# Two feed-forward layers computed only for each token's two chosen experts, from lists sorted on chip

## What was changed

Every token still gets its gate values, but its normalized row is written twice to DRAM, with its gate and its index, into a list for each of its two experts. The place in the list is a running count by matmuls with a triangle of ones. When all tokens are in the lists, they are read back in 23 blocks of 512 rows (16 would do if each list were a multiple of 512; each of the 8 experts can add a part block, the blocks that no list fills read spare rows). A block loads its rows and the split weights of its expert by an address read from a table on chip, turns the rows, computes 4 chunks, turns the result back, multiplies it by the gates and scatters it by the index to a DRAM tensor with two rows a token. There the two rows of a token are read back and added to the residual. The first layer is done for all sequences, then the attention of all, with the routing of a sequence's second layer in the attention of the next one, then the second layer for all. The weights are split into records in DRAM at the start. Attention's arithmetic is as before, without a loop instruction and with its preparation between its own steps.

```diff
+ROWS = 512
+BLOCKS = 2 * TOKENS // ROWS + EXPERTS - 1
+REGION = TOKENS + ROWS
+SPARE = EXPERTS * REGION
+ROW = D + 4
+GATE_AT, INDEX_AT = D, D + 1
+NOWHERE = 1 << 20
+RECORD = 4 * F + 8
...
-FFN_CHUNKS = EXPERTS * CHUNKS
 LAG = 3
+FFN_CHUNKS = BLOCKS * CHUNKS
+
+BATCHES = {0: [(0, 1), (2, 3), (4, 5), (6, 7)], 1: [(s,) for s in range(SEQS)]}
...
+        wbuf = [sb(f"wbuf{k}", [P, RECORD], F32R) for k in range(2)]
+        zin = [sb(f"zin{k}", [P, TILES, ROW]) for k in range(3)]
...
         @block.sync
...
+            def pads(f):
+                sp.wait_ge(table_ready, f + 1)
+                for e in range(EXPERTS):
+                    at = sp.value_load(table[f][0:1, 2 * BLOCKS + e:2 * BLOCKS + e + 1], min_val=0, max_val=SPARE - ROWS)
+                    sp.dma_start(sorted_rows[f][bass.ds(at, ROWS)].rearrange("(i p) c -> p i c", p=P), pad[:])\
+                        .then_inc(padded[f], 16)
...
+            def load_block(f, b):
+                n = BLOCKS * f + b
+                at = sp.value_load(table[f][0:1, b:b + 1], min_val=0, max_val=SPARE)
+                e = sp.value_load(table[f][0:1, BLOCKS + b:BLOCKS + b + 1], min_val=0, max_val=EXPERTS - 1)
+                wait(sp, yrow_ready, n - 2)
+                if n >= 3:
+                    sp.wait_ge(y_sent[(n - 3) % 2], 16 * TILES * ((n - 3) // 2 + 1))
+                sp.dma_start(zin[n % 3][:], sorted_rows[f][bass.ds(at, ROWS)].rearrange("(i p) c -> p i c", p=P))\
+                    .then_inc(zin_loaded[n % 3], 16)
+                wait(sp, y_ready, n - 1)
+                sp.dma_start(wbuf[n % 2][:].bitcast(F32), records[bass.ds(e, 1)].rearrange("a p c -> (a p) c"))\
+                    .then_inc(w_loaded[n % 2], 16)
...
+            def ffn(f):
+                pads(f)
+                for n in range(routed(f, len(BATCHES[f]) - 2), routed(f, len(BATCHES[f]))):
+                    sp.wait_ge(scattered[n % 2], scattered_after(n))
+                sp.wait_ge(padded[f], 16 * EXPERTS)
+                if f == 0:
+                    sp.wait_ge(spare_padded, 32)
+                    for k in range(2):
+                        sp.wait_ge(rec_stored[k], 16 * EXPERTS)
+                for b in range(BLOCKS):
+                    load_block(f, b)
+                n = BLOCKS * (f + 1)
+                for k in range(2):
+                    sp.wait_ge(y_sent[k], 16 * TILES * ((n + 1 - k) // 2))
...
         @block.gpsimd
...
+            def scatter(f, b):
+                n = routed(f, b)
+                t0, t = tiles_of(f, b)
+                pool.wait_ge(placed, n + 1)
+                pool.wait_ge(z_copied, n + 1)
+                for i in range(t):
+                    for k in range(2):
+                        where = place[n % 2][:, k, i:i + 1].bitcast(U32)
+                        pool.indirect_dma_start(sorted_rows[f], bass.IndirectOffsetOnAxis(ap=where, axis=0),
+                                                zrow[k][:, t0 + i, :], None).then_inc(scattered[n % 2], 16)
...
+            def send(f, b):
+                n = BLOCKS * f + b
+                pool.wait_ge(yrow_ready, n + 1)
+                for i in range(TILES):
+                    where = zin[n % 3][:, i, INDEX_AT:INDEX_AT + 1].bitcast(U32)
+                    pool.indirect_dma_start(parts[f], bass.IndirectOffsetOnAxis(ap=where, axis=0), yrow[:, n % 2, i, :], None,
+                                            bounds_check=2 * TOKENS - 1, oob_is_err=False).then_inc(y_sent[n % 2], 16)
+
+            def add_parts(f, s):
+                src = xall[:, TILES * s:TILES * (s + 1)]
+                pool.wait_ge(y_loaded[s % 2], 16 * (SEQS // 2 * f + s // 2 + 1))
+                link(pool.tensor_tensor(src, src, ybuf[:, s % 2, :, 0], ALU.add))
+                pool.tensor_tensor(src, src, ybuf[:, s % 2, :, 1], ALU.add).then_inc(x1_ready if f == 0 else out_ready, 1)
...
         @block.scalar
...
+            def split_z(n):
+                act.wait_ge(zt_full, n + 1)
+                wait(act, up_done, CHUNKS * (n - 1))
+                act.activation(z_hi[:, n % 2], psum[:, ZT_BANK], ACT.Copy).then_inc(z_hi_ready, 1)
+            def gelu(m):
+                n, c = m // CHUNKS, m % CHUNKS
+                act.wait_ge(up_done, m + 1)
+                bias = wbuf[n % 2][:, 4 * F + c:4 * F + c + 1].bitcast(F32)
+                bank = psum[:, UP_BANK + m % 3]
+                wait(act, split_done, m - CHUNKS + 1)
+                if c % 2:
+                    wait(act, down_done, m - CHUNKS + 1)
+                    act.activation(h_hi[:, c], bank, ACT.Gelu_apprx_tanh, bias=bias)
+                act.activation(h[:, c], bank, ACT.Gelu_apprx_tanh, bias=bias).then_inc(gelu_done, 1)
+
+            def take_y(n):
+                act.wait_ge(down_done, CHUNKS * (n + 1))
+                wait(act, yt_full, n - 1)
+                bias = wbuf[n % 2][:, 4 * F + CHUNKS:4 * F + CHUNKS + 1].bitcast(F32)
+                act.activation(y_s[:, n % 2], psum[:, Y_BANK + n % 2], ACT.Identity, bias=bias).then_inc(y_ready, 1)
...
         @block.vector
...
+            def split_h(m):
+                c = m % CHUNKS
+                dve.wait_ge(gelu_done, m + 1)
+                wait(dve, down_done, m - CHUNKS + 1)
+                if c % 2 == 0:
+                    link(dve.tensor_copy(h_hi[:, c], h[:, c]))
+                dve.tensor_tensor(h_lo[:, c], h[:, c], h_hi[:, c].bitcast(F32), ALU.subtract).then_inc(split_done, 1)
+            def make_rows(n):
+                dve.wait_ge(yt_full, n + 1)
+                if n >= 2:
+                    dve.wait_ge(y_sent[n % 2], 16 * TILES * (n // 2))
+                gates = zin[n % 3][:, :, GATE_AT:GATE_AT + 1].broadcast_to([P, TILES, D])
+                dve.tensor_tensor(yrow[:, n % 2], psum[:, YT_BANK].rearrange("p (i d) -> p i d", i=TILES), gates, ALU.mult)\
+                   .then_inc(yrow_ready, 1)
+
...
         @block.tensor
...
+            def count_before(f, b):
+                t = tiles_of(f, b)[1]
+                use_misc("prefix", f, b)
+                pe.wait_ge(chosen_ready, routed(f, b) + 1)
+                o = psum[:, MISC_BANK, 0:t * EXPERTS].rearrange("p (i e) -> p i e", i=t)
+                mm(o, tri16[:], both16[:, 0:t], start=True, stop=False)
+                for lag in range(1, t):
+                    mm(o[:, lag:t], ones16[:], both16[:, 0:t - lag], start=False, stop=False)
+                mm(o, ones16[:], chosen[f][:, b, None, :].broadcast_to([P, t, EXPERTS]), start=False, stop=True)\
+                    .then_inc(misc_full, 1)
+
...
+            def turn_in(n):
+                pe.wait_ge(zin_loaded[n % 3], 16 * (n // 3 + 1))
+                wait(pe, z_lo_ready, n)
+                for i in range(TILES):
+                    ins = nc.tensor.transpose(psum[:, ZT_BANK, i * P:(i + 1) * P], zin[n % 3][:, i, 0:D], ident[:])
+                ins.then_inc(zt_full, 1)
...
+            def up(m):
+                n, c = m // CHUNKS, m % CHUNKS
                 if c == 0:
+                    pe.wait_ge(w_loaded[n % 2], 16 * (n // 2 + 1))
+                    pe.wait_ge(z_hi_ready, n + 1)
+                    pe.wait_ge(z_lo_ready, n + 1)
+                wait(pe, gelu_done, m - 2)
+                w, o = wbuf[n % 2], psum[:, UP_BANK + m % 3]
+                hi, lo = w[:, c * P:(c + 1) * P], w[:, F + c * P:F + (c + 1) * P]
+                mm(o, hi, z_hi[:, n % 2], start=True, stop=False)
+                mm(o, hi, z_lo[:, n % 2], start=False, stop=False)
+                mm(o, lo, z_hi[:, n % 2], start=False, stop=True).then_inc(up_done, 1)
+
...
+            def down(m):
+                n, c = m // CHUNKS, m % CHUNKS
+                pe.wait_ge(split_done, m + 1)
+                if c == 0:
+                    wait(pe, y_ready, n - 1)
+                w, o = wbuf[n % 2], psum[:, Y_BANK + n % 2]
+                hi, lo = w[:, 2 * F + c * P:2 * F + (c + 1) * P], w[:, 3 * F + c * P:3 * F + (c + 1) * P]
+                mm(o, hi, h_hi[:, c], start=(c == 0), stop=False)
+                mm(o, hi, h_lo[:, c], start=False, stop=False)
+                mm(o, lo, h_hi[:, c], start=False, stop=(c == CHUNKS - 1)).then_inc(down_done, 1)
...
+            def turn_out(n):
+                pe.wait_ge(y_ready, n + 1)
+                wait(pe, yrow_ready, n)
+                for i in range(TILES):
+                    ins = nc.tensor.transpose(psum[:, YT_BANK, i * P:(i + 1) * P], y_s[:, n % 2, i * P:(i + 1) * P], ident[:])
+                ins.then_inc(yt_full, 1)
...
+            def ffn(f):
+                first, last = FFN_CHUNKS * f, FFN_CHUNKS * (f + 1)
+                turn_in(BLOCKS * f)
+                for m in range(first, last):
+                    n, c = m // CHUNKS, m % CHUNKS
+                    up(m)
+                    if m >= first + LAG:
+                        down(m - LAG)
+                    if c == 0 and n + 1 < BLOCKS * (f + 1):
+                        turn_in(n + 1)
```

(337 more changed lines are left out.)

1361 lines of the change are left out of this document (522 added, 839 removed).

## What the kernel has to compute

```python
x = x + 0.5 * _L0_ffn_ref(_layernorm(x), gamma, beta, Wg, W1, b1, W2, b2)
x = x + _L0_attn_ref(_layernorm(x), wq, wk, wv, wo)
x = x + 0.5 * _L0_ffn_ref(_layernorm(x), gamma, beta, Wg, W1, b1, W2, b2)

# _L0_ffn_ref
residual = x
xn = (x - mu) / jnp.sqrt(var + 1e-05) * gamma + beta
combine, idx = _top2_gate(xn, Wg)          # the two largest of 8 gates, made to sum to 1
gates = jnp.einsum('bns,bnse->ebn', combine, jax.nn.one_hot(idx, n_expert))
def body(acc, params):                     # once for each expert
    w1, b1e, w2, b2e, g = params
    h = jax.nn.gelu(jnp.einsum('bnd,df->bnf', xn, w1) + b1e, approximate=True)
    y = jnp.einsum('bnf,fd->bnd', h, w2) + b2e
    return (acc + g[..., None] * y, None)
return residual + out
```

## The kernel as it stood

| what | before |
|---|---|
| median of 3 runs | 1389.59 us |
| profiled execution, span | 1392.0 us |
| TensorE matmul busy | 1298.3 us (93%), 6850 instructions |
| TensorE weight load busy | 891.9 us (64%) |
| VectorE busy | 1022.6 us (73%) |
| ScalarE busy | 867.1 us (62%) |
| GpSimd busy | 320.5 us (23%) |
| chain that ended last: matmuls | 82% of the span |
| DMA | 10.69 MB, mean 8 GB/s |

### One profiled run, no edit

One profiled execution on the slowest core, in us unless ns is written; L12 is line 12 of the kernel. 1 busy time (PEld: TensorE's weight loads), 2 busy tenths in 40 slices (PEclk: granted clock), 3 DMA queues, 4 the chain that ended last, 5 costly groups with the idle time before them and its releaser, 6 DMA issues.

```text
span 1392.0 us, 23959 instructions
## 1 busy us (share of the span) xinstructions
PE 1298.3 (93%) x6850; PEld 891.9 (64%) x6881; DVE 1022.6 (73%) x2310; ACT 867.1 (62%) x1402; POOL 320.5 (23%) x278
## 2 busy tenths in 40 slices
PE   5959999999999999999999999999999999999788
PEld 3735677656775577656776567765676657766465
DVE  6847597866887678875878668786688767877355
ACT  4824677547775577646676577754777557765455
POOL 2211052111421132220521205221242114121112
PEclk9969999999999999999999999999999999999889
DMA  4000000000000000000000000000000000000000
GB/s 127 24 0 8 1 1 1 1 18 1 1 1 6 14 1 1 1 10 9 1 1 1 18 1 1 1 1 18 1 1 1 10 2 1 1 1 9 1 0 8
DMA packets 15391, 10.69 MB, mean 8 GB/s; under 512 B 1218, under 2 KB 14196, under 8 KB 15236
## 3 DMA queue, kind: packets, MB, share of 16 engines
q1 hardware_dynamic: 14084, 8.49, 2.2%
q10 hardware_dynamic: 1152, 0.38, 0.1%
HBM read 6.76 MB, written 2.10 MB: 6 GB/s over the span
## 4 chain that ended last, share of the span: by engine, by line
PE 82%; DVE 10%; issue 4%; POOL 1%; ACT 1%; another core or an unknown queue 0%; DVEq 0%; DMA 0%; POOLq 0%; ACTq 0%
PE psum L1095 10%; PE psum L1071 8%; PE psum L1097 8%; PE psum L1073 8%; PE psum L1072 8%; PE psum L1096 8%; PE psum L1153 6%; PE psum L1038 6%; PE psum L1182 5%; PE psum L1194 5%; PE psum L1087 4%; PE psum L1154 2%; PE psum L1185 2%; DVE negmax L891 2%; DVE aug L878 1%
## 5 line engine op out<-in xcount | busy, mean ns | idle before, releaser
L558 ACT ACTIVATE h<-psum,smallT 128x512 f32<-128x512 f32 x512 | 349.2, 684 | 51.6 <-PE psum L1073 32.8
L798 DVE TENSOR_TENSOR h_lo<-h,h_hi 128x512 fp32r<-128x512 f32 x512 | 354.6, 721 | 0.9 <-ACT h L558 0.6
L557 ACT ACTIVATE h_hi<-psum,smallT 128x512 fp32r<-128x512 f32 x256 | 176.1, 688 | 187.0 <-PE psum L1073 183.1
L891 DVE TENSOR_REDUCE negmax<-psum 128x1 f32<-128x384 f32 (+3 forms) x352 | 217.6, 637 | 77.1 <-PE psum L1154 66.4
L595 ACT ACTIVATE probs<-psum 128x1024 f32<-128x1024 f32 (+3 forms) x256 | 175.4, 704 | 157.7 <-PE psum L1185 155.7
L787 DVE CAST h_hi<-h 128x512 fp32r<-128x512 f32 x256 | 128.9, 504 | 164.5 <-ACT h L558 164.5
L450 POOL TENSOR_TENSOR acc<-acc,part 128x512 f32<-128x512 f32 x96 | 135.2, 1408 | 455.8 <-DVE part L808 455.8
L1095 PE MATMUL psum<-h_hi,w_hi 128*128 128x512 f32 x512 | 224.6, 439 | 6.4 <-DVE h_lo L798 6.2
L1071 PE MATMUL psum<-xn_hi,w_hi 128*128 128x512 f32 x512 | 217.5, 425 | 5.8 <-DVE w_lo L675 3.5
L1073 PE MATMUL psum<-xn_hi,w_lo 128*128 128x512 f32 x512 | 204.7, 400 | 0.0
L1072 PE MATMUL psum<-xn_lo,w_hi 128*128 128x512 f32 x512 | 203.8, 398 | 0.0
(11 more groups left out here) (127 smaller groups left out, 1627.0 us busy)
## 6 DMA issues: line engine op xcount, KB each, us to landing
probs<-L_ffn_W SPq DMA_DIRECT2D x16, 256.0 KB, 3.3
x_in<-L_attn_x SPq DMA_DIRECT2D x8, 256.0 KB, 3.4
out<-x_out SPq DMA_DIRECT2D x8, 256.0 KB, 3.0
ident<-table_identity ACTq DMA_DIRECT2D x1, 64.0 KB
mask_f<-table_mask ACTq DMA_DIRECT2D x1, 64.0 KB
mask_f<-table_mask_turned ACTq DMA_DIRECT2D x1, 64.0 KB
wqkv<-L_attn_wq ACTq DMA_DIRECT2D x1, 64.0 KB
pick_f<-table_pick SPq DMA_DIRECT2D x1, 64.0 KB
```

What stands on the lines that cost most here:

```text
L557: act.activation(h_hi[:, c], psum[:, up_bank(m)], ACT.Gelu_apprx_tanh, bias=bias)
L558: act.activation(h[:, c], psum[:, up_bank(m)], ACT.Gelu_apprx_tanh, bias=bias)\
L798: dve.tensor_tensor(h_lo[:, c], h[:, c], h_hi[:, c].bitcast(F32), ALU.subtract)\
L891: dve.tensor_reduce(negmax[:, tile, h0:h0 + len(heads)], src, AX_X, ALU.max, negate=True)\
```

## Measured

Slower: a run takes 19.3% more time than it did.

The changed kernel takes 1660.38 us (median of 4 runs, 1656.72 to 1664.61), the kernel before 1392.34 us beside it. The ratio is 1.193, with a 95% interval of 1.186 to 1.200: 268 us slower.

The account below looks back on a forecast made before the run. The prediction took the kernel before as bound by TensorE almost throughout. Removing 465 us of chunks leaves 925 us; 505 us added, mostly weight stalls, gives 1430 us, predicted as 1435 us, range 1300 to 1600 us.

Parts of the forecast that it names:

- The chunks removed: Feed-forward on TensorE: of 512 chunks at about 1.43 us each, 184 remain, 265 us; 465 us leave the path.
- The wait for weights: Each block: a 1.05 MB record takes 6 to 7 us, some 2 us hidden; stall 5.5 us, 250 us for 46 blocks.
- The step that failed: Added time in the blocks: weights are the largest term, their buffer free only after the block two before gives its result.
- The clock: TensorE's falling clock during the weight stall, counted within the 5.5 us a block and given no size of its own.
- everything outside the blocks: 660 us kept besides feed-forward, plus start 75 us, way into attention 35, routing before second layer 55, last additions 45.
- The start: Kernel start: writing weight records and 64 scatters from GpSimd, assumed 1 to 1.5 us each, adds 75 us.
- the way into attention: Between the first layer and attention, which no longer overlap: adds 35 us.
- the end: Last additions, 16 at 1.4 us on GpSimd behind their loads: adds 45 us.
- The way from the last scores to the second layer: The last sequence's routing between attention and the second layer: adds 55 us.
- The other side: In the blocks: fast records leave only 2 us of stall, saving 160 us, about 1275 us; faster by over 2% had 0.34.

## Afterwards

### Why the prediction was wrong

The forecast was 1435 us, with a range of 1300 to 1600 us; the kernel took 1660.38 us. The direction, slower than before, was the likeliest of three and came true; the size did not.

**The main cause.** The kernel is slower although it computes 184 chunks in place of 512, because a block takes 17.9 us (two layers of 411 us for 23 blocks each) where its computing takes 6.5. Of the 11.4 us between, TensorE stands idle for 8.1 us (186 of the 411 us of a layer), nearly all of it in waits for transfers that start too late; in the other 3.3 us its matmuls run longer than they do without waits, at a granted clock of 0.72 in place of 1.00. The rows of the next block may be asked for only when the four scatters of the block three before have landed, and the weights only when the block two before has given its result. With five row buffers alone the kernel took 1423.29 us. With five row buffers and three weight buffers, and all the work still done, the kernel took 1162.09 us, 498 us less than the changed kernel and 0.835 of the kernel before.

**The chunks removed.** The forecast put 1.43 us on a chunk and took 465 us off the path. That held: where neither transfer held it up, a block of four chunks, with its rows turned in and its result turned out, took 6.5 us with TensorE fully busy, against the 5.7 + 1 us of the forecast.

**The wait for weights.** The forecast named a stall of 5.5 us a block behind a record that lands after 6 to 7 us and hides behind 2 us of work. This wait exists and its size was near: a record landed after 4.8 us and TensorE waited 4.0 us for it in the block whose timeline was read. The kernel with five row buffers, in which this is the only wait for a transfer left in each block, took 1423.29 us at 12.9 us a block, against 12.2 us in the forecast. The 1435 us were in effect the time of that kernel, which was not the one predicted. The Trainium skill, in "DMA: Bandwidth & Descriptors", section "Anatomy of one DMA — SWDGE (gpsimd) path", fits a transfer as about 2.0 us plus its bytes at 436 GB/s; for 1.05 MB that would be an estimate of 4.4 us. The fit is for transfers issued from GpSimd and these are issued from SyncE, but the trace's 4.8 us is near it.

**The step that failed** is the sentence that called the weights the largest term and let each block wait for them alone. It put 5.5 us a block, 250 us in all, where the blocks lost 11.4 us each, 523 us in all. It never followed the row buffers. A block's index lies in its row buffer and is read by the scatters, so the buffer is held by the last engine of the pipeline. From the start of a result's turn to the landing of the next rows it is 2.1 us of turn and copy, 7.1 us for four scatters and their landing, and 2.8 us of load, 12 us; then 7.2 us of TensorE work follow until the next result is turned out. This ring, the chain of steps that leads from one load back to the next, is 19.15 us long in the block whose timeline was read, and the ring of the weights, 12.9 us where it stood alone, runs inside it. Taking the weight loads away therefore saved 18 us, and five row buffers saved 237 us. The scatters had been priced at 1 to 1.5 us each, which is right (1.29 us apart), but only for the start of the kernel, where they were in the sum; in the blocks they were not.

**The clock.** The forecast folded a falling clock into the stall. The granted clock was 0.72 in the layers, a mean of its two levels of 1.2 and 2.4 GHz: most matmuls behind a wait ran at the lower one, and it was 1.00 in a stretch without such waits. Held at 0.98 by added matmuls the kernel took 1599.21 us, so that the clock is worth about 61 us (give or take 15, by the spread of the runs), net of what those matmuls cost; the two waits were still there. "TensorE: Matmul & The Clock Gate" of the Trainium skill, section "HAM oscillation — how this bites in real kernels", describes the same picture, waits for DMA between short bursts that each begin at the low clock; the trace agrees, with up matmuls 0.42 us apart right after a wait and 0.23 us apart later in the same block. It is not so behind every wait: after the next one for weights, at 476.5 us, the first two were 0.33 and 0.24 us apart before the spacing became 0.42 us.

**The rest.** The forecast gave everything outside the blocks 870 us (660 us kept, 210 us added), and the trace has 836 us. The sum hides errors that cancel. The start takes 151 us until the first rows are asked for, where 75 us were forecast on top of the 18 us before the first up matmul of the kernel before; the way into attention takes 63 us instead of 35, the end 59 instead of 45. The way from the last scores to the second layer takes 39 us instead of 55, and attention took 524 us for eight sequences, where the 660 us leave 642 after the first 18; no run shows why it took 118 us less. Of the 228 us by which the profiled span passes the sum of 1430, the blocks make +262 and the rest -34.

**The other side.** The strongest way to a faster kernel was that records land fast enough to leave 2 us of stall, for 1275 us. The records did land faster than estimated, in 4.8 us, but their landing time was not what held the block: with the later weight loads left out altogether the kernel still took 1642.68 us.

### What to carry to other kernels

For every buffer of a pipeline, write down which instruction is the last to read it, and follow the ring from there to the next load and back: a few bytes of index that the last stage reads can hold a whole buffer, and cost a transfer each way. Two rings that run side by side hide each other, so that removing the shorter one shows next to nothing (18 us here), removing the longer one shows only the difference (237 us), and removing both shows the price (515 us). Before a load is made smaller, ask when it may start: with five row buffers in place, a third weight buffer recovered all but 16 us of what leaving the weight loads out recovered.

### What the runs showed of the hardware

- A scatter of 128 rows of 512 bytes kept GpSimd for 0.99 us in the mean, the starts of two in a row lie 1.29 us apart in the changed kernel, and the median from issue to landing is 2.2 us. Four for a block take 4.9 us of GpSimd, close to the 6.5 us of a block without waits.
- Loads of 1.05 MB landed after a median of 4.8 us in the changed kernel, and after 5.3 us with five row and three weight buffers, when all transfers together ran at 222 GB/s; TensorE was still busy for 93.49 of 100 us.
- Taking 44 weight loads out (46 MB) changed the kernel by 18 us of 1660, and 16 us of 1162 part the kernel with five row and three weight buffers from the one with five row buffers that leaves those loads out. So the traffic of the weights had little share in the loss.
